# Moving the second layer's context keys and values from the first feed-forward stage into the joined first stage

**Trace summary.** One profiled execution on the slowest core, in us unless ns is written; L12 is line 12 of the kernel. 1 busy time (PEld: TensorE's weight loads), 2 busy tenths in 40 slices (PEclk: granted clock), 3 DMA queues, 4 the chain that ended last, 5 costly groups with the idle time before them and its releaser, 6 DMA issues.

```text
span 1549.5 us, 21783 instructions
## 1 busy us (share of the span) xinstructions
PE 1338.6 (86%) x7242; PEld 772.9 (50%) x7242; DVE 1070.5 (69%) x2667; ACT 739.5 (48%) x1030; POOL 538.1 (35%) x462
## 2 busy tenths in 40 slices
PE   6769999998899878879998979799998789688897
PEld 4423333332488756644443355344434587444796
DVE  5568888886654377667567767675777888676654
ACT  3325656556776346423334445233444644245664
POOL 3211111112410043106877622168864357001212
PEclk9869999999799998879999999799999889799999
DMA  4894333300000001553431307714400020630001
GB/s 154 229 190 140 63 67 65 63 15 2 28 1 1 1 1 68 156 170 70 96 67 30 115 35 215 189 25 96 96 28 28 9 27 32 155 65 3 1 1 55
DMA packets 80440, 110.37 MB, mean 71 GB/s; under 512 B 17167, under 2 KB 56265, under 8 KB 78537
## 3 DMA queue, kind: packets, MB, share of 16 engines
q1 hardware_dynamic: 80329, 108.98, 28.5%
HBM read 70.55 MB, written 37.80 MB: 70 GB/s over the span
## 4 chain that ended last, share of the span: by engine, by line
PE 41%; POOLq 19%; DVE 14%; issue 11%; ACT 7%; SPq 3%; DVEq 2%; DMA 2%; POOL 1%; ACTq 0%
POOLq L1159 18%; PE banks L1270 6%; PE banks L1612 5%; PE banks L1627 5%; PE banks L1212 4%; PE banks L1245 3%; PE banks L2198 3%; PE banks L2228 2%; SPq L709 2%; DVE mask_rows L1440 1%; PE banks L2746 1%; PE banks L1223 1%; DVE max_parts L1444 1%; ACT x_feat L1405 1%; PE banks L2216 1%
## 5 line engine op out<-in xcount | busy, mean ns | idle before, releaser
L1405 ACT ACTIVATE x_feat<-banks,key_bias 128x1024 f32<-128x1024 f32 x160 | 176.5, 1114 | 265.0 <-PE banks L1252 206.9
L1158 POOL TENSOR_TENSOR x_feat<-x_feat 128x1024 f32<-128x1024 f32 (+1 forms) x112 | 242.9, 2169 | 96.2 <-ACT x_feat L1405 87.5
L1212 PE MATMUL banks<-stacks 128*128 128x512 f32 (+4 forms) x640 | 225.3, 400 | 36.0 <-DVE max_parts L1433 15.1
L1270 PE MATMUL banks<-x_feat,v_group 128*32 128x512 f32 (+4 forms) x1312 | 231.2, 568 | 8.7 <-ACT x_feat L1405 6.0
L1405 ACT ACTIVATE x_feat<-banks 128x1024 f32<-128x1024 f32 (+2 forms) x224 | 178.8, 841 | 112.3 <-PE banks L1245 111.0
L1212 PEld LDWEIGHTS banks<-stacks 96*128 96x128 bf16 (+1 forms) x640 | 78.5, 138 | 219.3 <-DVE max_parts L1433 93.7
L1245 PE MATMUL banks<-stacks 99*128 99x512 bf16 (+3 forms) x512 | 131.4, 348 | 20.1 <-ACT x_feat L1405 12.1
L1182 POOL TENSOR_SCALAR_AFFINE_SELECT x_feat<-x_feat 128x256 f32<-128x256 f32 x128 | 53.6, 421 | 246.0 <-ACT x_feat L1405 244.3
L1433 DVE CUSTOM_DVE_ANT_0 scratch<-banks,mask_rows 128x512 f32<-128x512 f32 x128 | 88.1, 689 | 48.1 <-PE banks L1212 48.0
L1251 PE MATMUL banks<-stacks 128*128 128x512 f32 x256 | 110.8, 433 | 9.5 <-DMA stacks<-neg_max_parts_r 9.5
L1612 PE MATMUL banks<-stacks 128*128 128x512 f32 x384 | 101.6, 403 | 7.3 <-DVE stacks L1594 6.4
(11 more groups left out here) (308 smaller groups left out, 2480.2 us busy)
## 6 DMA issues: line engine op xcount, KB each, us to landing
stacks<-q_parts_r SPq DMA_DIRECT2D x18, 512.0 KB, 7.0
stacks<-k_parts_r SPq DMA_DIRECT2D x18, 512.0 KB, 10.5
q_parts_r<-stacks SPq DMA_DIRECT2D x16, 512.0 KB, 3.0
k_parts_r<-stacks SPq DMA_DIRECT2D x16, 512.0 KB, 3.0
v_group<-v SPq DMA_DIRECT2D x14, 512.0 KB, 14.9
stacks<-q_parts SPq DMA_DIRECT2D x16, 384.0 KB, 5.0
stacks<-q_parts SPq DMA_DIRECT2D x16, 256.0 KB, 7.5
w_even<-in_w SPq DMA_DIRECT2D x4, 1024.0 KB, 14.1
```

Of the source, the lines that this page charges most:

```text
L1158: e.tensor_tensor(total, total, p, ALU.add)
L1212: m = e.matmul(PS[:, bank, at:at + wide], q[0:rows, h, qt * P:(qt + 1) * P], keys[0:rows, h, k0:k0 + wide], start=True, stop=True, skip_gr ...
L1270: m = e.matmul(PS[w * h:w * (h + 1), bank, t.q0:CH], V[:, h, :], PB[:, t.index % 2, h // 2, h % 2, 0:CH - t.q0], start=t.first, stop=t.las ...
L1405: e.activation(dst, PS[:, 2 * (st % 2):2 * (st % 2) + 2, 0:CH - t.q0], ACT.Exp, scale=A.scale, bias=bias).then_inc(s.p_ready, 1)
```

**Timings so far.**

| | before |
|---|---|
| median of 3 runs | 1546.41 us (1544.52 to 1548.49) |
| the profiled execution's own time / its span | 1551.2 us / 1549.5 us |
| busy: PE / DVE / ACT / POOL | 86% / 69% / 48% / 35% |
| chain that ended last: PE / POOLq / DVE / issue / ACT / SPq | 41% / 19% / 14% / 11% / 7% / 3% |
| SPq line 709 in that chain | 2% |
| mean granted TensorE clock | 0.935 of full speed |

**Reference program.**

```python
# first block
qkv = _ln(x, g1, be1) @ w_qkv + b_qkv
ckv = context @ w_ckv + b_ckv
...
x = x + attn_out
hdn = _ln(_ln(x, g2, be2), gf, bf) @ w1 + b1
hdn = jax.nn.gelu(hdn, approximate=False)
x = x + (hdn @ w2 + b2)
# second block, layer 0: q = x, k = v = context, 4 heads
Q = jax.nn.relu(q @ Wq + bq)
K = jax.nn.relu(k @ Wk + bk)
V = jax.nn.relu(v @ Wv + bv)
...
```

**Change tried.** The context's keys and values of the second block's first layer are made in the front. TensorE makes the keys at the 11th score chunk from the end of the front's maxima, the values of batch 0 at the 8th, 6th and 4th, and those of batch 1 behind the last of the maxima. ScalarE and GpSimd finish them at the end of the front. GpSimd's repetition of the context moves from the attention stage into the front, at item 11. The loads of that layer's weights (4 of 256 KB) and of `rows1` (1536 KB to 128 partitions) move from the attention stage to the head of the front's SyncE program, ahead of the ones. In the first feed-forward the context's instructions are gone from all engines, and VectorE does chunk 3's moments and chunk 0's low token parts ahead of its four weight casts.

```diff
@@ -324,9 +329,6 @@
 
         for w, name in ((W0.w1, "w1"), (W0.w2, "w2")):
             e.dma_start(w, kp(a[name])).then_inc(ld.w1c, 16)
-        e.dma_start(RB[:, :, :], a["rows1"].partition_broadcast(P)).then_inc(ld.w1a, 16)
-        load_layer(e, 0, ld.w1a)
-
     def load_layer(e, l, sem):
         for n in "qkvf":
             e.dma_start(W1[l][n], kp(a["W" + n][l])).then_inc(sem, 16)
...
+    REPEAT_AT = 11
+    KEYS_BEHIND, VALUES_BEHIND = 11, {8: (0, 0), 6: (0, 1), 4: (0, 2)}
     MAXIMA_FROM, MAXIMA_EACH = 22, 3
 
     def in_order(items):
@@ -577,8 +581,16 @@
             for place in ((1,), (2,))[not is_feature]:
                 for x in front_maxima(A, i, place):
                     attention_chunk(e, A, *x, 0, -1)
+        need(e, s.left, len(items[0]))
+        e.wait_ge(stored0.v_taken, len(items[1]))
         for x in front_maxima(A, len(items[0]), 0):
             attention_chunk(e, A, *x, 0, -1)
+            if x[0] == "A" and len(A.chunks) - x[2] == KEYS_BEHIND:
+                context_keys_tensor(e, cx)
+            if x[0] == "A" and len(A.chunks) - x[2] in VALUES_BEHIND:
+                context_values_tensor(e, cx, *VALUES_BEHIND[len(A.chunks) - x[2]])
+        for j in range(3):
+            context_values_tensor(e, cx, 1, j)
 
     def front_scalar(e, s, tn, tnc, nm, items, cols):
 
@@ -608,6 +620,8 @@
                 second(*last)
             last = it, i
         second(*last)
+        context_keys_scalar(e, cx)
+        context_values_scalar(e, cx)
 
     def buffers_vector(e):
 
@@ -675,11 +689,19 @@
             make(*of)
         maxima(len(items[0]), 0)
 
-    def front_gpsimd(e, s, items):
+    def front_gpsimd(e, s, tn, items):
 
         for i, it in enumerate(items[0]):
+            if i == REPEAT_AT:
+                e.wait_ge(tn.taken, KT * 3)
+                context_repeat_gpsimd(e)
             e.wait_ge(s.second_part, i + 1)
             e.tensor_tensor(part(it, i, 2), RBUF[:, i % 2, 0:it.n], part(it, i, 1), ALU.subtract).then_inc(stored0.split, 1)
+        e.wait_ge(stored0.v_taken, len(items[1]))
+        e.wait_ge(s.product, len(items[0]))
+        fill(e, KBD, 0.0)
+        e.drain().then_inc(cx.cleared, 1)
+        context_gpsimd(e, cx)
 
     def stored_after(e, feat, val):
 
@@ -711,6 +733,8 @@
 
     def front_sync(e, items, A):
 
+        load_layer(e, 0, ld.w1a)
+        e.dma_start(RB[:, :, :], a["rows1"].partition_broadcast(P)).then_inc(ld.w1a, 16)
         ones_sync(e, A)
         for number, (is_feature, it, i) in enumerate(in_order(items)):
             store_item(e, is_feature, it, i)
@@ -1715,22 +1739,19 @@
         e.tensor_tensor(four(dst, c), four(dst, c), wide(r), ALU.add).then_inc(s.finished, 1)
 
 
-    def first_ffn_tensor(e, s, sp, cs, nf, tn):
+    def first_ffn_tensor(e, s, sp, nf, tn):
 
         def turn_one(c, k):
             e.wait_ge(nf.normed, 2 * c + 2)
             turn_alone(e, tn, c, k, 3, KT * c + k, Y3)
-        context_tensor(e, cs)
         for k in range(KT):
             turn_one(0, k)
-        e.wait_ge(cs.keys_ready, 1)
-        e.wait_ge(cs.values_ready, B)
         def between(c, m):
             if m in (4, 6) and c + 1 < NC:
                 turn_one(c + 1, m // 2 - 2)
         ffn_tensor(e, s, sp, between)
 
-    def first_ffn_scalar(e, s, sp, cs, n2, nf, tn):
+    def first_ffn_scalar(e, s, sp, n2, nf, tn):
 
         cols = (COLS["gf"], COLS["bf"])
         split_high(e, sp, W0_FF, 0)
@@ -1739,8 +1760,6 @@
         square_root(e, n2, 2)
         for h in range(2):
             normalise_pair(e, nf, 0, h, Y3, Y3)
-        context_keys_scalar(e, cs)
-        context_values_scalar(e, cs)
         for k in range(KT):
             take_alone(e, tn, 0, k, 3, cols)
             split_tokens_scalar(e, s, tn, 0, k)
@@ -1774,15 +1793,15 @@
         attention_moments(e, n2, 2)
         for c in range(NC // B):
             scaling(e, nf, c)
+        scaling(e, n2, 2)
+        attention_moments(e, n2, 3)
+        for k in range(KT):
+            split_tokens_vector(e, s, 0, k)
         e.wait_ge(sp.w_high, 1)
         for i in range(4, 8):
             a = slice(CH * i, CH * (i + 1))
             h = e.tensor_copy(W_H[:, a], W0_FF[:, a])
         h.then_inc(sp.w_high, 1)
-        scaling(e, n2, 2)
-        attention_moments(e, n2, 3)
-        for k in range(KT):
-            split_tokens_vector(e, s, 0, k)
         scaling(e, n2, 3)
         def between(c, m):
             if m == 0 and 0 < c < NC - 1:
...
-        context_gpsimd(e, cs)
...
@@ -2038,7 +2056,7 @@
     WF = WA
     KBD = WF[:, 0:616].rearrange("p (m b n) -> p m b n", m=KT, b=B)
     NK = 4 * SC + 1
-    REP = WF[:, 640:640 + KT * B * NK].rearrange("p (k b n) -> p k b n", k=KT, b=B)
+    REP = WF[:, 3584:3584 + KT * B * NK].rearrange("p (k b n) -> p k b n", k=KT, b=B)
     VB = WF[:, 640:640 + 768].rearrange("p (b j n) -> p b j n", b=B, j=3)
     PTURN = WF[:, 1408:1408 + 768].rearrange("p (s j n) -> p s j n", s=2, j=3)
     QT = WF[:, 2560:2560 + 2048].rearrange("p (s m n) -> p s m n", s=2, m=KT)
@@ -2051,15 +2069,15 @@
     LVAL = [VS[:, 1, P + D * i:P + D * (i + 1)] for i in range(4)]
     LSTEPS = 4 * (NC + 2) + 2
 
-    def context_prepare_gpsimd(e):
-
-        fill(e, KBD, 0.0)
+    def context_repeat_gpsimd(e):
+
         fill(e, REP[:, :, :, 4 * SC:NK], 0.0)
         for k in range(KT):
             e.tensor_copy(REP[:, k, :, 0:4 * SC].rearrange("p b (h n) -> p b h n", h=4),
                           CTXT[:, k, :].rearrange("p (b n) -> p b n", b=B).unsqueeze(2).broadcast_to([P, B, 4, SC]))
-
-    def context_tensor(e, s):
+        e.drain().then_inc(cx.repeated, 1)
+
+    def context_keys_tensor(e, s):
 
         e.wait_ge(ld.w1a, 80)
         for m in range(KT):
@@ -2067,27 +2085,31 @@
                 mm = e.matmul(PS[:, m, 0:B * SC], W1[0]["k"][:, k, m * P:(m + 1) * P], CTXT[:, k, :],
                               start=k == 0, stop=k == KT - 1)
         mm.then_inc(s.key_product, 1)
+
+    def context_values_tensor(e, s, b, j):
+
         ones, bias = ONES_ROW[0:1, 0:KROWS], row(RB, ROWS_L1, "bv0")
-        for b in range(B):
-            for j in range(3):
-                cols = slice(64 * j, 64 * j + P)
-                o = PS[0:KROWS, 4 + b, j * P:(j + 1) * P]
-                for k in range(KT):
-                    e.matmul(o, REP[:, k, b, KROWS * j:KROWS * (j + 1)], W1[0]["v"][:, k, cols], start=k == 0, stop=False,
-                             skip_group_check=True)
-                mm = e.matmul(o, ones, bias[0:1, cols], start=False, stop=True, skip_group_check=True)
-        mm.then_inc(s.value_product, 1)
+        if (b, j) == (0, 0):
+            e.wait_ge(s.repeated, 1)
+        cols = slice(64 * j, 64 * j + P)
+        o = PS[0:KROWS, 4 + b, j * P:(j + 1) * P]
+        for k in range(KT):
+            e.matmul(o, REP[:, k, b, KROWS * j:KROWS * (j + 1)], W1[0]["v"][:, k, cols], start=k == 0, stop=False,
+                     skip_group_check=True)
+        mm = e.matmul(o, ones, bias[0:1, cols], start=False, stop=True, skip_group_check=True)
+        if (b, j) == (B - 1, 2):
+            mm.then_inc(s.value_product, 1)
 
     def context_keys_scalar(e, s):
 
         e.wait_ge(s.key_product, 1)
+        e.wait_ge(s.cleared, 1)
         for m in range(KT):
             for h in range(2):
                 rows = slice(64 * h, 64 * h + 64)
                 at = COLS["L1k"] + m
-                last = e.activation(KBD[rows, m, :, SC * h:SC * (h + 1)],
+                e.activation(KBD[rows, m, :, SC * h:SC * (h + 1)],
                                     PS[rows, m, 0:B * SC].rearrange("p (b n) -> p b n", b=B), ACT.Relu, bias=COL[rows, at:at + 1])
-        last.then_inc(s.keys_ready, 1)
 
     def context_values_scalar(e, s):
 
...
```

More of the change, by code:

```diff
@@ L133, in __init__ @@
     def __init__(self, s):
-        self.key_product, self.keys_ready, self.value_product, self.values_ready, self.zeros_found = s
+        self.key_product, self.cleared, self.value_product, self.values_ready, self.repeated = s
+class ZeroSems:
+    def __init__(self, s):
+        self.zeros_found, = s
 class LayerSems:
@@ L1805, in first_ffn_vector, with first_ffn_gpsimd @@
         add_sums(e, s, NC - 1)
-    def first_ffn_gpsimd(e, sp, cs, zs, n2):
+    def first_ffn_gpsimd(e, sp, zs, n2):
         g2 = row(RA, ROWS_L0, "g2")
@@ L3111, in program @@
     wd, hot, wq = sems(9, WindowSems, 26), sems(8, HotSems, 1), sems(9, QuerySems, 9)
-    cx = sems(3, ContextSems, 5)
+    cx, cz = sems(1, ContextSems, 5), sems(3, ZeroSems, 1)
     ln0 = ln(1)
@@ L3204, in _ @@
         clear_slots(e, at0)
-        front_gpsimd(e, p0, items0)
+        front_gpsimd(e, p0, tn0, items0)
         nxt()
-        context_prepare_gpsimd(e)
         triangle_gpsimd(e, at0)
         nxt()
-        first_ffn_gpsimd(e, sp0, cx, cx, ln02)
+        first_ffn_gpsimd(e, sp0, cz, ln02)
         nxt()
@@ L3238, in _ @@
         nxt()
-        first_ffn_tensor(e, ff0, sp0, cx, ln0f, tn0f)
```

(5 more changed lines are left out.)

**Outcome.** Slower: a run takes 0.66% more time than it did.

The changed kernel was timed twice, each time beside the kernel before on the same chip. First it took 1559.45 us (median of 4 runs) against 1545.47 us, ratio 1.0066, 95% interval [1.0038, 1.0095]; later 1556.88 us (6 runs) against 1549.56 us (17 runs), ratio 1.0046, interval [1.0029, 1.0062]. It is slower, by about 7 to 10 us by the ratios. The medians of the first timing lie 14.0 us apart; against the 1549.3 and 1549.6 us that the kernel before took in the later timings, with 31 and 17 runs, it would be 10 us.

A forecast was written before the change was run, and what follows sets the result against it. The prediction took TensorE's order to bound the first feed-forward's start and SyncE's gapless issues to hold up the front. Its sum, -4.5 + 2 + 1.5 + 6 = +5 us, gave 1551.5 us, range 1542.5 to 1558.5.

The forecast's parts named there:

- The loads: Head of SyncE's front program: five loads ahead of the 36 issues of ones delay the front by 6 us, all on the path.
- The products between the score chunks: Front's score chunks: four pieces (keys 2.4 us, values 1.7 us each) partly hide behind VectorE's reductions and cost 2 us.
- The values behind the last transposition: End of the front: three values, then ScalarE's and GpSimd's finish and the barrier, about 106.5 against 105.2, cost 1.5 us.
- The attention: Stage between front and first feed-forward: the prediction's sum has no term for it, so 0 us.
- The feed-forward's gain: First feed-forward's start: 12.8 us leave TensorE, 5.3 us on the path; VectorE's later weight casts may cost some; 4.5 us gain.
- The strongest way to the other side: Front: five issues take 2 us, TensorE's additions hide, 5.3 us gain less 1 or 2 remains: 1542 us; faster by over 0.3%: 0.2.

**Why the prediction had the side right and the size too small.**

**Main cause.** The change is slower because five loads were put at the head of the queue whose issues set the pace of the first stage, and because the context's products keep the row maxima waiting at its end; what the feed-forward gains is less than the two together. SyncE issues 36 small copies of ones from 6.23 to 32.3 us, and only then the first store. With the five loads ahead, that store comes at 37.99 instead of 32.33 us. Moving nothing but these loads, in the kernel before, cost 0.43% [0.20, 0.67] of the time; putting them behind the tenth pair of stores, in the changed kernel, left it 0.16% [-0.07, 0.40] slower than before instead of 0.46% [0.29, 0.62]. The products count about as much in the whole time: the changed kernel without them was 0.13% [-0.03, 0.30] slower than before. Without them the front's last transposition of row maxima came 17.1 us after VectorE's last value, with them 19.1 us, and 22.4 us in one profile of four, at the low clock.

**The account.** Differences to the kernel before, read from two profiles of the changed kernel. The last value is the last block of values that VectorE makes in the front; the last transposition is TensorE's turning of the last row maxima:

| stretch | first profile | second profile | predicted |
|---|---|---|---|
| up to the last value of the front (loads) | +7.2 | +7.7 | +6 |
| from there to the last transposition (four products between score chunks) | +5.9 | +2.6 | +2 |
| to the attention's first product (three values behind) | +0.7 | +0.7 | +1.5 |
| attention | +1.8 | +2.1 | 0 |
| feed-forward's start to its first product | -5.4 | -5.1 | -4.5 |
| sum | +10.2 | +8.0 | +5 |

By the ratios the whole was about +10 us (1.0066) in the first timing and +7 us (1.0046) in the second. So the forecast of +5 us was about 2 to 5 us too small. About 2 us of that are the attention, which was put at nothing, and 1 to 2 us the first stretch.

**The loads** were said to delay everything in the front by their issue time, 6 us. That is right for the first store, 5.7 and 6.0 us late. The ground given for the size, that the 1536 KB load took 6.75 us to issue in the attention, did not repeat: at the head of the front its issue took 0.91 us, and the first two weight loads, 256 KB each, took 2.34 and 1.39 us. The five together took 6.6 us, so the size came out near by luck. By the last value the delay had grown to 7.2 and 7.7 us. About 1.6 us of this is not the loads' place: with the loads moved behind the tenth pair of stores and the first store back at 32.30 us, the last value was still 1.6 us late. With the loads alone moved, in the kernel before, it was 6.6 us late behind a store 5.5 us late. What makes the rest has not been shown.

The Trainium skill, in Perfetto Trace Analysis, section "What 'DMA-bound' means", lists as a limit of its own the issuing engine's sequencer track when it is solid with DMA slices. The trace agrees: 36 issues in 26.06 us without a gap and, in TensorE, a wait of 9.5 us for the stacks that were loaded back.

**The products between the score chunks** were counted as 2 us because VectorE sets the pace there and some of the work would hide. In the first profile they cost 5.9 us, in the second 2.6 us. With the products left out 0.6 us of it stays, so the products themselves cost 5.3 and 2.0 us. The sum took a value as 1.7 us, from a stretch in which the clock was 0.50. In the first profile, at a clock of 0.50 over the three values, one took 1.67 us, and VectorE idled 1.2 to 1.4 us behind each: of 7.1 us of products (keys 2.1, three values at 1.67) three quarters were paid. In the second profile the clock was 1.00 over the values and one took 0.92 us: of 4.8 us, 2.0 us were paid. Two more profiles of kernels with these products, with the loads moved late and with VectorE's old order in the feed-forward, went like the second (+2.7 us each in this stretch). So 2 us is what the products cost in three profiles of four, but not as it was worked out: a value was priced at the low clock, and at that clock much less hides, as a score product of 512 columns then takes TensorE 0.61 us, nearly as long as VectorE's 0.69 us. The forecast gave one number where there are two.

**The values behind the last transposition** hide for the most part behind the DMA of the maxima rows: the attention's first product was delayed by 0.7 us more than the transposition, where the forecast had 1.5 us. The chain was as forecast: three values, then ScalarE's and GpSimd's finish, then the barrier, which now releases that product. The barrier itself moved further, from 4.4 to 7.6 us behind the transposition.

**The attention** was taken as unchanged, and this step missed. From its first product to the feed-forward it took 304.9 to 306.6 us in the four profiles with the products in the front and 303.2 to 303.8 us in the four without. Two things part the same eight profiles. With the products the barrier opens as the attention starts; without them 2.6 to 4.7 us ahead of it, so that SyncE issues the next loads earlier against TensorE's work. And further on TensorE waits for the DMA of the maxima rows three or four times, 1.4 to 1.9 us in sum, against once and 0.6 us without the products. One such wait, before and in the first profile:

```profile
261.46 1.03 PE L1245 MATMUL banks<-stacks 99*128 99x512 bf16 x4
```

```profile
276.62 1.04 PE L1269 MATMUL banks<-stacks 99*128 99x512 bf16 x4 [0.67 <-DMA stacks<-neg_max_parts]
```

In this unit of attention the changed kernel lost 0.85 us, at a granted clock of 1.00 in both. SyncE issued the rows 13.3 us into the unit both times; why they land later, and whether the later barrier has to do with it, has not been shown. In the second profile 1.2 us more were lost where the granted clock was 0.89 against 1.00, which may be chance.

**The feed-forward's gain** came in size: 5.1 to 5.4 us at the first product and 4.6 to 5.2 us at the second layer's first product, against a forecast of 4.5 us. Its ground was half wrong. The forecast said that TensorE's order bounds the start, with 5.3 us on the path, and that VectorE's weight casts, which now come later, may cost some of it. TensorE's order did bound the start at the low clock of 0.50. But once it is out of the way VectorE's old order bounds it next: with that order in the changed kernel the first product came 16.4 us after the stage's start, against 12.9 to 13.2 us with the new one and 18.3 us before, and TensorE waited 5.5 us for VectorE's low token parts. With the context's products still in the feed-forward but a clock of 1.00 there, it came at the same 16.4 us. So with VectorE's old order, taking the products away is worth 1.9 us when the clock is low and nothing when it is high; the new order is worth the other 3.2 to 3.5 us once they are gone. The new order alone, with the products left in the feed-forward, was not run.

**The strongest way to the other side** was that the loads find room in the queue and take 2 us, and that the products hide, for 1542 us, 4.4 us below the kernel before. Neither did. With the loads moved behind the stores and the products left out the kernel reached 0.9981 [0.9959, 1.0002] of the time before, about 3 us less, and the interval does not exclude that nothing was gained.

**What to carry to other kernels.**

Before moving work into an early stage, find the engine or queue whose own sequence sets that stage's end, and put what is new behind that sequence: five loads that nobody needed before 97 us held up the first store by about 6 us ahead of the stores and not at all behind them. A product put between short steps of a producer and a consumer of like pace is paid in part even where the consumer sets the pace: here 2.0 of 4.8 us at the high clock and 5.3 of 7.1 us at the low one. Where the engine waits for a DMA a product is nearly free for that engine, but look at what else waits for it: here the barrier moved by 3.2 us while the next product moved by 0.7 us. And when a stage's start has two chains of like length, a change to one of them is worth only their difference, which the clock may turn round from run to run.

**What the runs showed of the hardware that was not expected.**

- The same eight matmuls (154 columns, float32) took 2.42 us at the head of the feed-forward in one profile and 1.32 us in another of a kernel with the same code there. The granted clock was 0.50, its lower level of 1.2 GHz, over the first 18 us of that stage in the first of them, and 1.00, 2.4 GHz, over the context's products in the other.
- The issue of a load on SyncE's queue took from 0.40 to 3.06 us for loads of the same 256 KB, and 0.47 (when issued at 62 us in the kernel with late loads), 0.91 to 1.21 (at the head of the front) or 6.75 us (in the attention) for the same 1536 KB. The longest ones stood behind several other large transfers, but some that stood there took only 0.57 to 0.64 us; what sets the time of one has not been shown.
- The DMA of the same maxima rows, issued 2.0 us behind the last transposition in each profile, released the attention's first product 6.9 us behind it in the kernel before, and 8.2 to 9.1 us in the other three kernels without the products in the front.
